# Router and slot sort first; top-32 search, one-hots and value selection spread over the experts of an unrolled loop

### What is the reference?

```python
def _L0_attn_ref(x, Wq, Wk, Wv, Wo):                 # x: (2, 512, 256), H = 128, k = 32
    k_idx = jnp.argsort(keys, axis=-1)
    top_keys, bot_keys = k_sorted[:, :, -k:], k_sorted[:, :, :k]
    top_vals, bot_vals = v_sorted[:, :, -k:, :], v_sorted[:, :, :k, :]
    attn_top = softmax(q[..., None] * top_keys[:, :, None, :]);  attn_bot = ...
    out = where(q > 0, attn_top @ top_vals, attn_bot @ bot_vals)
    return out @ Wo.T
def _L0_ffn_ref(x, gate_w, w1, w2, w3, sw1, sw2, sw3):   # E = 64, TOPK = 6, CAPACITY = 128
    gate_vals, idx = top_k(softmax(xf @ gate_w.T), 6)
    buf = slots[expert, position] -> token            # in order of the tokens
    h = silu(xe @ w1.T) * (xe @ w3.T);  ye = h @ w2.T    # for every expert
    routed = sum of ye * gate;  z = silu(xf @ sw1.T) * (xf @ sw3.T) @ sw2.T
    return routed + z
x = x + _L0_attn_ref(layernorm(x)) + _L0_ffn_ref(layernorm(x))
x = x + _L1_attn_ref(layernorm(x)) + _L1_ffn_ref(layernorm(x))
```

### Which lines change?

The router's logits are computed as soon as the tokens are transposed; its softmax, top 6 and the slot sort follow right after the first of the search's eight rounds. The other rounds, the positions, the one-hot comparisons, the key parts and the selection of values are given to single experts of the loop (`early_work`, `VALUES`). The one-hots are made for half a batch at a time in two buffers, and the values of one attention group at a time. The weights of the first four experts are loaded early. The loop is written out for all 64 experts; the attention's steps (four for each of 16 groups) start at expert 15 and go at 11 steps in 8 experts. Two subtractions of the query parts move from VectorE to GpSimd, the last two of the six shared-expert pieces move into the first experts, and the ternary weights are made in experts 40 to 55. All eight output products stand behind the loop.

```diff
-        ONEHOT = 2 * HG * P // 2
-        onehot = carve(ONEHOT, at=ex_at).bitcast(BF16)
+        ONEHOT = HG * P // 2
+        onehot = [carve(ONEHOT, at=at).bitcast(BF16) for at in (ex_at, early)]
...
-        x1_at = [(), (), (0,), ()]
-        oT_at = [(), (0, 1, 2), (3, 4, 5), (6, 7)]
+        FIRST_STAGE = 15
+        def stages(e):
+            bounds = [max(0, x - FIRST_STAGE) * 11 // 8 for x in (e, e + 1)]
+            return range(bounds[0], bounds[1])
+        VALUES = {10 + i: i for i in range(4)} | {17 + i: 4 + i for i in range(4)}
+        VALUES |= {28 + i: 8 + i for i in range(4)} | {35 + i: 12 + i for i in range(4)}
...
+            def weights(e):
+                sp.dma_start(w13r[e % SLOTS], w_13[e]).then_inc(s_wm[e % SLOTS], 16)
+                sp.dma_start(w2r[e % SLOTS], w_2[e]).then_inc(s_wm[e % SLOTS], 16)
+            for e in range(SLOTS):
+                weights(e)
+            sp.wait_ge(s_gate, 1)
+            sp.dma_start(tok_tab[0:N, :].rearrange("(t p) d -> p t d", p=P), xn[:, :, :]).then_inc(s_tab, 16)
...
+            def positions_everywhere(n):
+                b, part = divmod(n, 2)
+                if part == 0:
+                    sp.wait_ge(s_lost, 16 * Q4 * (b + 1))
+                if n:
+                    sp.wait_ge(s_ohp, 4 * n)
+                sp.dma_start(onehot[min(n, 1)], lo_tab[b, part * HG // 2:(part + 1) * HG // 2]
+                             .rearrange("g s a n -> (g s a n)").partition_broadcast(P)).then_inc(s_ohl, 16)
...
+            for e in range(E):
+                if e + SLOTS < E:
+                    sp.wait_ge(s_yp, e + 1)
+                    weights(e + SLOTS)
+                if e in (5, 23):
+                    positions_out(e // 20)
+                if e in (6, 14, 24, 32):
+                    positions_everywhere((6, 14, 24, 32).index(e))
+                if e in (7, 25):
+                    keys_out(e // 20)
+                if e in (8, 26):
+                    keys_in(e // 20)
+                if e in (9, 27):
+                    keys_again(e // 20)
+                if e == 10:
+                    q_rows(0)
+                for n in stages(e):
+                    m, s = divmod(n, 4)
+                    if s == 1 and m + 1 < NG:
+                        q_rows(m + 1)
...
+            pool.wait_ge(s_abs, 2)
+            for e in range(SLOTS):
                 token_gather(e)
+            pool.wait_ge(s_qpart, 2)
+            pool.wait_ge(s_qmp, 2)
+            nc.gpsimd.memset(sk_all, 0.0).then_inc(s_fill, 1)
+            token_gather(SLOTS)
+            for i in range(2, 4):
+                shared_hidden(i)
...
+            xnT_copies(0, range(TPB))
+            keys_copies(0)
+            xnT_copies(0, range(TPB, NT))
+            act.wait_ge(s_lgs, 1)
+            nc.scalar.activation(sc[:, :, 0:E], lg, ACT.Exp).then_inc(s_lge, 1)
+            keys_copies(1)
...
+            for e in range(E):
+                if e == 0:
+                    shared_tanh(4)
+                if e == 1:
+                    shared_tanh(5)
+                mine = list(stages(e))
+                if mine:
+                    attention(mine[0])
+                if e + 1 < E:
+                    tanh(e + 1, (e + 1) % SLOTS)
+                if len(mine) > 1:
+                    attention(mine[1])
+                if e + 2 < E:
+                    u = (e + 2) % SLOTS
+                    tokens_in(e + 2, u, xe[:, u, D + e + 2:D + e + 3])
+                if e == E - 1:
+                    for t in range(4):
+                        oT_copy(t)
+                scale_out(e, e % SLOTS, 16 * (1 + e // 2))
...
+            def top_round(b, r):
+                if r == 0:
+                    dve.wait_ge(s_keys, b + 1)
+                c = slice(8 * r, 8 * r + 8)
                 for side in range(2):
+                    note(nc.vector.max(topv[:, b, side, c], keys[:, b, side, :]))
+                settle()
+                for side in range(2):
+                    note(nc.vector.max_index(topi[:, b, side, c], topv[:, b, side, c], keys[:, b, side, :]))
+                settle()
+            def take_away(b, r):
+                c = slice(8 * r, 8 * r + 8)
+                for side in range(2):
+                    note(nc.vector.match_replace(keys[:, b, side, :], topv[:, b, side, c],
+                                                 keys[:, b, side, :], -3.0e38))
+                settle()
...
+            def compare(n):
+                dve.wait_ge(s_ohl, 16 * (n + 1))
+                w = onehot[min(n, 1)]
+                nc.vector.tensor_scalar(w, w, const("slot"), None, ALU.is_equal).then_inc(s_oh, 1)
+            def select(m):
+                dve.wait_ge(s_ohp, m + 1)
+                sets = selm[:, m % 8, :, :, :].rearrange("p s c x -> p (s c) x")
+                pick = picked[min(m // 4, 1)]
+                link(nc.vector.tensor_tensor(pick.rearrange("p (n x d) -> p n x d", n=8, x=16),
+                                             PS[2][:, 0:D].rearrange("p (n x d) -> p n x d", n=8, x=16),
+                                             sets.unsqueeze(3).broadcast_to([P, 8, 16, DV]), ALU.mult))
+                nc.vector.tensor_reduce(vals[:, m, :, :, :].rearrange("p s g d -> p (s g) d"),
+                                        pick.rearrange("p (n x d) -> p n d x", n=8, x=16), AX, ALU.add)\
+                  .then_inc(s_vals, 1)
+                dve.wait_ge(s_vals, m + 1)
+            top_round(0, 0)
+            router_shift()
+            take_away(0, 0)
...
+            def early_work(e):
+                if e == 0:
+                    top_round(0, 1)
+                if e == 1:
+                    take_away(0, 1)
+                if e == 2:
+                    top_round(0, 2)
+                if e == 3:
+                    take_away(0, 2)
+                if e == 4:
+                    top_round(0, 3)
+                if e == 5:
+                    positions(0)
+                if e == 6:
+                    key_parts(0)
+                if e == 7:
+                    cells(0)
+                if e in (8, 9):
+                    shared_gate(e - 4)
+                if e in (9, 16, 27, 34):
+                    compare((9, 16, 27, 34).index(e))
+                if e in (12, 15, 18, 21):
+                    top_round(1, (e - 12) // 3)
+                if e in (13, 16, 19):
+                    take_away(1, (e - 13) // 3)
+                if e == 22:
+                    positions(1)
+                if e == 23:
+                    key_parts(1)
+                if e == 24:
+                    cells(1)
+                if 40 <= e < 56:
+                    ternary((e - 40) // 8, e - 40, slice((e - 40) % 8, (e - 40) % 8 + 1))
...
+            for e in range(E):
+                mine = list(stages(e))
+                hidden_T(e, e)
+                if mine and mine[0] < 4 * NG and mine[0] % 4 == 2:
+                    out_copy(mine[0] // 4)
+                if e + 1 < E:
+                    hidden(e + 1, e + 1)
+                if e in VALUES:
+                    select(VALUES[e])
+                if mine:
+                    normal(mine[0])
+                if len(mine) > 1:
+                    if mine[1] < 4 * NG and mine[1] % 4 == 2:
+                        out_copy(mine[1] // 4)
+                    normal(mine[1])
+                early_work(e)
...
+            xn_transposes(0, range(TPB))
+            pe.wait_ge(s_wqkg, 32)
+            pe.wait_ge(s_xnT, TPB)
+            qk_product(1, 0, s_kp)
+            xn_transposes(0, range(TPB, NT))
+            pe.wait_ge(s_xnT, NT)
+            for t in range(NT):
+                last = product(PS[6][:, t * E:(t + 1) * E], [(xnT[:, c, tok(t)], wg[:, c, :]) for c in range(DC)])
+            last.then_inc(s_lgp, 1)
+            qk_product(1, 1, s_kp)
...
+            def values(m, e):
+                pe.wait_ge(s_hT, e + 1)
+                pe.wait_ge(s_oh, m // 4 + 1)
+                pe.wait_ge(s_vps, (m // 8 + 1) * TPB)
+                for side in range(2):
+                    for c in range(4):
+                        head = (m % 8) * 4 + c
+                        row = ((head % (HG // 2)) * 2 + side) * P
+                        at = (side * 4 + c) * 32
+                        for a in range(PARTS):
+                            last = nc.tensor.matmul(PS[2][:, at:at + 32], onehot[min(m // 4, 1)][:, row:row + P],
+                                                    vparts[a][:, m // 8, head, :], start=(a == 0),
+                                                    stop=(a == PARTS - 1), skip_group_check=True)
+                last.then_inc(s_ohp, 1)
...
+            for e in range(E):
+                mine = list(stages(e))
+                if e + 1 < E:
+                    tokens_T(e + 1, 16 * (1 + (e + 1) // SLOTS))
+                if mine:
+                    attention(mine[0])
+                if e == E - 1:
+                    for t in range(4):
```

(143 more changed lines are left out.)

280 lines of the change are left out of this document (81 added, 199 removed).

### What does the profiler show before the change?

How to read it: one execution, slowest core, us unless ns; L and a number is a source line. 1 busy time by engine, 2 the same in 40 slices (tenths; PEclk the granted TensorE clock), 3 DMA queues, 4 the chain that set the end, 5 groups by cost and what they waited for, 6 DMA issues and landing times.

```text
span 547.6 us, 9676 instructions
## 1 busy us (share of the span) xinstructions
PE 432.2 (79%) x2800; PEld 291.1 (53%) x2800; DVE 364.0 (66%) x960; ACT 206.1 (38%) x593; POOL 261.3 (48%) x237
## 2 busy tenths in 40 slices
PE   2952971438999999999999899887899894957758
PEld 1641630415666566656666565665346783846536
DVE  4799999853665555555556555417688595878973
ACT  2554321014555555545555454301854030211121
POOL 4331764031777777777777766310040270125353
PEclk9985987657999999999999999997999999788988
DMA  8511182362999999999999999272001976566302
GB/s 294 225 73 83 36 297 49 86 215 77 240 273 250 253 264 264 262 264 259 268 263 269 258 246 241 45 225 67 1 1 21 208 112 112 126 127 140 82 1 77
DMA packets 60579, 91.09 MB, mean 166 GB/s; under 512 B 23608, under 2 KB 39320, under 8 KB 60120
## 3 DMA queue, kind: packets, MB, share of 16 engines
q1 hardware_dynamic: 47656, 69.51, 43.9%
q0 software_dynamic: 12896, 21.24, 18.9%
HBM read 71.81 MB, written 18.12 MB: 164 GB/s over the span
## 4 chain that ended last, share of the span: by engine, by line
PE 38%; DVE 23%; DMA 19%; SPq 7%; issue 7%; ACT 6%; ACTq 0%; POOL 0%; DVEq 0%
PE ps L1438 28%; DMA big<-kr_dram 7%; DMA big<-in_w 4%; DVE big L1416 3%; SPq L524 3%; DMA routed<-big 2%; PE ps L1443 2%; PE ps L1581 2%; DVE big L1053 2%; DVE big L1113 2%; DVE big L1111 2%; PE ps L1557 2%; DVE big L1050 2%; DMA big<-in_w_gate 2%; DVE big L1057 2%
## 5 line engine op out<-in xcount | busy, mean ns | idle before, releaser
L1438 PE MATMUL ps<-big 128*128 128x352 f32 (+3 forms) x768 | 215.4, 429 | 14.0 <-DVE xs L1207 5.4
L1438 PEld LDWEIGHTS ps<-big 128*128 128x128 f32 (+1 forms) x768 | 142.8, 194 | 73.8 <-issue 31.9
L657 POOL DMA_INDIRECT routed<-big x64 | 102.0, 1594 | 51.2 <-ACT big L814 41.6
L650 POOL DMA_INDIRECT big<-tok_tab,big x64 | 63.5, 993 | 52.4 <-DVE big L1124 21.4
L1138 DVE SCALAR_TENSOR_TENSOR big<-big,ps 128x176 f32<-128x176 f32 x64 | 21.6, 338 | 76.2 <-issue 43.0
L1438 PE MATMUL ps<-xnT,big 128*128 128x512 f32 (+1 forms) x104 | 51.0, 645 | 16.9 <-ACT big L769 14.5
L1416 DVE TENSOR_TENSOR big<-ps,big 128x512 f32<-128x512 f32 x64 | 41.7, 676 | 9.4 <-PE ps L1733 9.4
L808 ACT ACTIVATE big<-ps 128x176 f32<-128x176 f32 x64 | 20.4, 318 | 63.0 <-PE ps L1438 55.5
L1438 PEld LDWEIGHTS ps<-xnT,big 128*128 128x128 f32 (+1 forms) x104 | 20.4, 203 | 42.5 <-issue 39.7
L1146 DVE COPY big<-ps 88x256 f32<-88x256 f32 x64 | 26.7, 418 | 21.4 <-PE ps L1557 13.5
L1733 PE MATMUL ps<-big 128*128 128x128 bf16 x256 | 22.6, 237 | 22.4 <-DMA big<-kr_dram 13.9
(11 more groups left out here) (200 smaller groups left out, 685.2 us busy)
## 6 DMA issues: line engine op xcount, KB each, us to landing
big<-in_w SPq DMA_DIRECT2D x64, 352.0 KB
big<-in_w SPq DMA_DIRECT2D x64, 176.0 KB
big<-q_dram SPq DMA_DIRECT2D x144, 32.0 KB
big<-kr_dram SPq DMA_DIRECT2D x24, 192.0 KB
big<-kr_dram SPq DMA_DIRECT2D x72, 64.0 KB
big<-lo_tab SPq DMA_DIRECT2D x2, 2048.0 KB, 7.9
kr_dram<-big SPq DMA_DIRECT2D x12, 256.0 KB, 4.5
routed<-big POOLq DMA_DIRECT2D x2, 1152.0 KB
```

The costliest lines, as they stand in the source:

```text
L650: nc.gpsimd.indirect_dma_start(xe[:, e % SLOTS, :], None, tok_tab, bass.IndirectOffsetOnAxis(ap=sidx[:, e:e + 1], axis=0))\
L657: nc.gpsimd.indirect_dma_start(routed[e % 2], bass.IndirectOffsetOnAxis(ap=sidx[:, e:e + 1], axis=0), ye[:, e % 2, :], None, compute_op=AL ...
L1438: last = nc.tensor.matmul(o, w, m, start=(n == 0), stop=(n == len(pairs) - 1))
```

### How long did it take before?

| what | value |
| --- | --- |
| time, median of 3 runs (lowest to highest) | 552.32 us (548.15 to 552.55) |
| profiled execution, its own time | 549.67 us |
| its span in the profile | 547.6 us, 9676 instructions |
| granted TensorE clock, mean of the span | 0.919 of full speed |
| busy: TensorE matmul, VectorE, ScalarE, GpSimd | 432.2, 364.0, 206.1, 261.3 us |
| DMA moved | 91.09 MB, mean 166 GB/s |

### What did the forecast say?

VectorE was taken to bound the kernel up to the first expert, TensorE and DMA nearly alike the loop. A 43 us early gain, less 13 in the loop and 3 on output products, gave 27 us: 526 us, range 509 to 544.

### What happened to the run time?

The kernel now needs 9.3% more time.

The kernel became slower: 603.5 us median (596.65 to 612.84) against 550.26 us (546.73 to 555.4), a ratio of 1.093 with a 95% interval of 1.087 to 1.099. The profiled execution shown here is a somewhat slower one than the median, 608.85 us with a span of 607.1 us.

The account below looks back on a forecast made before the run.

Parts of the forecast that it names:

- The early part: Ahead of the first expert: search rounds, one-hots and value selection leave VectorE's chain; indices about 68 us, first product 76, gain 43.
- some 5 us: Between slot sort and slot indices: ScalarE and GpSimd, with their shared-hidden work, hold the sort's result back some 5 us.
- I put the loop at 248 us instead of 235: Expert loop: added VectorE work, moved value products and denser attention lengthen it from 235 to 248 us, giving back 13.
- TensorE's 47.60 of 50 us: Expert loop before: TensorE busy 47.60 of 50 us, DMA engines 0.99, so two limits lie close together.
- the products moved in: Expert loop: the values' two TensorE blocks, 4.95 and 5.24 us, move in; no TensorE work is saved.
- VectorE's 57 us: Expert loop: about 57 us of VectorE work is added where VectorE was busy 29.34 of 50 us.
- VectorE's order as the price: Expert loop: added VectorE work stands in order between an expert's steps; experts with a search round take about 4 us, not 3.5.
- a slower end: Expert loop: each expert grows by 0.7 us, 45 us over 64, eating the gain; about 556 us; chance of slower 0.08.
- saturated queues: Expert loop: saturated queues, together with in-order VectorE work, lengthen every step in the slower case, 0.7 us an expert.
- 3 us more for the output products: Behind the expert loop: the output products take 3 us more, subtracted from the gain.

### Why was the prediction wrong?

Forecast were 526 us, in a range of 509 to 544; measured was 603.5 us, 9% slower than before.

**The main cause.** The loads of the attention's query rows, which have a single buffer, were moved in the issuing engine's order so that they start too late. In the kernel before, a group's load went out 0.7 us after the logits had freed the buffer (203.63 to 204.36 us) and 8.9 us ahead of the next logits. In the loop written out, the engine comes to it only behind its wait for that expert's second product and behind the next weights: in the group read, 5.2 us after the buffer was free (380.76 to 385.96 us) and 2.7 us before the logits wanted the rows, with an issue that alone takes 3.0 us. TensorE waited for them 36.5 us in 13 waits, against 0.5 us before. With a second buffer, so that each load goes out a group earlier, and nothing else altered, the kernel took 559.65 us instead of 603.5, and its loop (from the first expert's product to the last copy of a hidden tile) 57.1 us less in the profiled executions. With the two issues swapped in order alone it took 566.17 us. And the kernel before, with only these loads issued two experts later, went from 550.26 to 648.54 us. The cause is thus shown from both sides. It makes 57.1 of the 105.6 us by which the loop grew, and 44 of the 53 us that were lost; the other 48.5 us of the loop are another matter (below).

The Trainium skill, "DMA: Bandwidth & Descriptors", section on the anatomy of one DMA, gives a fixed cost of about 2.0 us a transfer on the GpSimd path, most of it the confirmation that the data have landed. Here, on SyncE's path and behind 528 KB of weights, the logits started 3.1 us after the last issue had ended (388.96 to 392.07 us); no run separates the landing from the queueing.

**The early part: right in time, not in what held it.** The prediction took the search out of the chain ahead of the first expert, put the slot indices at 68 us and the first product at 76 us, a gain of 43 us. They came at 66.25 and 71.83 us, a gain of 47.4. Among its terms were some 5 us in which ScalarE and GpSimd, with their shared-expert work, hold the sort's result back. VectorE had indeed ended the sort at 60.1 us and waited 4.8 us, but for TensorE: it made products of the shared expert in one stretch from 45.79 to 64.70 us and the slots' transposes right behind them, while ScalarE's part was ready at 63.74 us. The size was right, by luck; the engine was another.

**The loop: the step that failed.** "I put the loop at 248 us instead of 235": it took 340.8. That sum had counted busy time only: TensorE's 47.60 of 50 us, the products moved in, VectorE's 57 us. It put the waits for loads at nothing and never asked when each load is issued and when it is wanted. TensorE stood idle in the loop for 74.6 us, against 14.5 before, and was busy 45.5 us longer. The diff showed what had moved: the loads went from right behind the freeing of their buffer to a place behind the end of an expert, while the attention at 11 steps in 8 experts, instead of one step an expert, wants them sooner. A full loop does not show how much lead its loads have: before, 8.9 us of lead left only 0.5 us of waiting to be seen.

**VectorE's order as the price: not this.** The prediction let experts with a search round take 4 us instead of 3.5 and called the in-order VectorE work the way to a slower end (0.7 us an expert, 556 us). The loop grew by 1.65 us an expert (105.6 / 64), but not for that: with the rounds in the loop cut to 64 of 512 keys the kernel still took 602.2 us, and experts 56 to 62, with no such work, took 5.20 us each. With the query rows in time the same cut gave 550.71 instead of 559.65 us and a loop 6.5 us shorter (one profiled execution of each), so some of it may then show. The other half of that sentence, saturated queues, is contradicted: over the loop the DMA share fell from 0.89 to 0.70.

**The clock, not counted at all.** The waits came with a lower granted clock: around one of 3.37 us, eight expert products took 2.21 us ahead of it and 3.43 us behind it. Over the loop the same 1410 matmuls kept TensorE busy 266.2 us at a mean granted clock of 0.86, and 236.4 us at 0.96 once the rows had two buffers: 29.8 of the 57.1 us are slower products, the other 27.3 us standing still. The Trainium skill, "TensorE: Matmul & The Clock Gate", section on what is actually happening, says that the clock has a low default and that activity releases it; this case agrees, with 0.86 granted in the loop with the late rows and 0.98 in the loop before.

**After the loop.** Forecast were 3 us more for the output products; the whole part behind the last copy took 1.3 us more.

**What stays open.** With the query rows in time the loop still takes 283.7 us, 48.5 more than before, which just eats up the gain of 47.4. By the mean times of an expert, the first 15 experts hold 16 us of it, experts 15 to 23 another 12, experts 24 to 39 another 20, and the rest 8; 8 us go off again, because the first attention group no longer stands ahead of the first copy. Two causes were tried on top of the second buffer, and neither gave much of it back. One is the issuing engine's standing still: it waits for the keys' store to land before it loads them, and weights stand behind it; expert 12 took 14.2 us there (though 5.6 us with the search shortened, where the engine stood still as long). With those loads issued two or three experts behind their stores, instead of one, the waits for weights fell from 15.0 to 3.6 us, the loop by 3.2 us and the time to 553.74 us. The Trainium skill, "DMA: Bandwidth & Descriptors", section on two DMAs through one engine not being ordered, asks for just this wait on the issuing engine. So the wait has to stay with the engine that issues the load, and what can be chosen is what stands behind it. The other is VectorE's search, whose shortening took 6.5 us from the loop. Some 39 us thus have no tested cause, if the two add. In the first 15 experts, where no attention runs, TensorE stood idle 18.8 of 69.1 us with two buffers, against 1.9 of 53.1 us before, and 9.0 us of that were waits for weights; GpSimd's shared-expert work ahead of the scatters (in the kernel after, ScalarE waited 4.96 us for a scatter up to 90.39 us) is seen there, but was not tried. From expert 40 on, where beside the ternary weights only the attention is denser, an expert takes 3.95 instead of 3.50 us, which would be 3/8 of an attention step more at 1.2 us a step; this was not tested by itself either.

### What carries over to other kernels?

When work is moved in a loop, write down for each load when its buffer becomes free, when the issuing engine comes to it in its own order, and when it is wanted; busy shares do not tell this. A load with one buffer belongs ahead of any wait that has nothing to do with it, and a second buffer is worth its space when the lead is shorter than issue plus landing: here 2.7 us of lead, and 6.1 us from the start of the issue to the first use (385.96 to 392.07 us). A lead that suffices in the kernel before is part of its tuning: here the late issue of one load, in a kernel otherwise unchanged, cost 98 us, more than twice what the change won ahead of the loop.

### What did the runs show of the hardware?

In the kernel before with its query rows issued two experts later, a wait of 5.54 us followed a lead of 2.2 us where the issue takes 3.42 us. The delay cost 98 us over 15 groups, 6.5 us a group, and TensorE's waits for the rows came to 82.7 us (5.5 us a group). TensorE's busy time for the same 2800 matmuls went from 432.2 us to 459.5 us, and the mean granted clock from 0.919 to 0.853. A wait that returns in each group thus cost more than itself.
